# Nine neighbours gathered instead of eight, sixteen one-hot slots, layer norms applied on ScalarE, and a spread order

## The chip, the cores and the metric

One Trainium2 chip, one of its cores. The metric is device microseconds of one execution, the median of the runs. An execution covers a graph layer and a mixture-of-experts layer over 8 batches of 1024 nodes with 128 features.

## The reference, cut to what matters

```python
# x: (8, 1024, 128) f32, adj: (8, 1024, 1024) int32
xs   = layernorm(x)
idx  = the 25 lowest column numbers j with adj[b, i, j] != 0      # top_k of -j
feats = xs[idx], absent ones -inf
agg  = feats.max over the 25;  if degree <= 25: agg = max(agg, 0)
x    = x + relu(concat([xs, agg]) @ W + b)
x2   = layernorm(x)
logits = x2 @ gate_w + gate_b;  top 2 of 16 experts, weights by softmax
x    = x + sum over the 2 experts of  w3_e( silu(x2 @ w1_e) * (x2 @ w2_e) ) * weight
```

## The kernel before, in words

**Stages.** A short start (weights, the first ranks, filling rows in DRAM), then 16 *chunks* of 512 nodes (`k`, two for each batch `b`; `h` is 0 or 1, the half of the batch), then the experts' 144 tiles of 128 rows, then a combination. The change touches the chunks only; the expert stage keeps its code.

**A chunk.** For each node the neighbours are numbered by rank 1 to 25 in the order of their columns. Ranks 1 to `SG` (8) are *gathered*: VectorE looks up the column of each rank in the row of ranks (`find_members`, one `max_index` call, which is MATCH_VALUE_LOAD and FIND_INDEX8, for each 128 nodes), works out row numbers (`neighbour_rows`), GpSimd issues one indirect DMA for each tile of 128 nodes and each rank (`gather`), and VectorE takes their maximum (`near_reduce`, tile 0 to 3 at the slots `REDUCED`). Ranks 9 to 25, `S` = 17 of them, are *slots*: for slot `s` a 128x4096 f16 one-hot matrix (column number of rank `SG+s+1` against the 1024 candidates) is multiplied with the features, which are kept as a high and a low f16 part: 16 matmuls of 128x512 into one PSUM bank (`slot_product`), then VectorE takes the running maximum (`take_max`). A one-hot is made by VectorE in one comparison, or, for the slots `ACT_SLOTS`, by ScalarE in four passes of 128x2048 (`distances`, two of Abs, and `finish_onehot`, two of Relu).

**Preparing and finishing.** While chunk `k` runs its slots, chunk `k+1` is prepared (`make_member`, `count_members` with a scan, `rank_members`, a DMA transpose of the ranks on SyncE's queue, `find_members`, `neighbour_rows`; for a new batch also `ln1_stats`, `root1`, `ln1_apply`, `hi_part`, `lo_part` and `store_features`, which writes the normalized features to DRAM, from where the gathers read), and chunk `k-1` is finished (`transpose_xs`, `transpose_near`, `agg_merge`, `gnn_product`, `gnn_out`, `ln2_stats`, `root2`, `ln2_apply`, `transpose_x2`, `logit_product`, `logits_out`, and once for each batch, in the chunk with h = 0, `route_first`, `route_product`, `route_second`). After the routing GpSimd scatters the batch's rows to the experts' places (`scatter`, 16 indirect DMAs).

**What sets the order.** All of it is written out by hand. Each engine has a function `slots` that goes through the slots `s` of one chunk and calls the pieces at fixed slots (`MEMBER_AT`, `FIND_AT`, `ROWS_AT`, `PAY_AT`, `LOGIT_AT`, `REDUCED`). VectorE takes its slot's pieces first and then makes the one-hot for slot `s + AHEAD` (3 ahead) and takes the maximum of slot `s`. ScalarE makes the distances four slots ahead and finishes three ahead. The one-hots lie in a ring of `NRING` = 5 SBUF buffers and 5 PSUM banks; before one is written anew, the product that read it must be done (`reused_after`).

GpSimd goes batch by batch: wait for the stored features, gather the 4 tiles of the chunk with h = 0, gather tiles 0 to 2 of the chunk with h = 1 (after its `nb_row` is there), `scatter` of the batch before, gather tile 3, then a signal `s_sent` that the scatter has landed, on which `ln2_apply` and `route_second` of VectorE wait. Tile `i` of a chunk goes into the same buffer `near[:, i]` as that of the chunk before, so a gather waits until `near_reduce` has read it (`s_red`).

Of the kernel before, what the change touches and what calls it, by code (L numbers as in the profile page):

```python
# [19 lines left out]
def build(nc, x, adj, W, bias, gate_w, gate_b, w1, w2, w3, out):  # L20
# [30 lines left out]
    assert SCALE * np.sqrt(C - 1) < 65504 and HALVES == 2 and SG == 8  # L51
# [25 lines left out]
    with ctx:  # L77
# [13 lines left out]
        wanted = sb("wanted", [P, SG], f16)  # L91
        found = sb("found", [P, CT, SG], u32)
# [5 lines left out]
        halves = sb("halves", [P, SG // 2, C], f32)  # L98
# [15 lines left out]
        std1 = sb("std1", [P, 3, NB], f32)  # L114
        stats2 = sb("stats2", [P, CT, 6], f32)
        mv2 = sb("mv2", [P, CT, 2], f32)
        std2 = sb("std2", [P, 3, CT], f32)
# [97 lines left out]
        s_std1 = sem("std1_done")  # L215
        s_hi = sem("hi_part_done")
# [11 lines left out]
        s_pay2 = sem("pay_second_done")  # L228
# [82 lines left out]
        LN2_VAR, LN2 = 3, 4  # L311
        HALF = 2
# [7 lines left out]
        def _(sp):  # L320
# [25 lines left out]
            def store_features(b):  # L346
                sp.wait_ge(s_ln1, LN1 * (b + 1))
                sp.dma_start(feat[ds(b * FEAT, N), :].rearrange("(t p) c -> p t c", p=P), xs[:, :, :])\
                    .then_inc(s_feat, 16)
# [107 lines left out]
        def _(pool):  # L457
# [23 lines left out]
            iota(wanted[:, :], [[1, SG]], 1, 0)  # L481
# [23 lines left out]
            def scatter(b):  # L505
                pool.wait_ge(s_pos, b + 1)
                pool.wait_ge(s_pay2, 2 * (b + 1))
# [53 lines left out]
        def _(act):  # L561
# [23 lines left out]

            def hi_part(k, b):
                act.wait_ge(s_ln1, LN1 * (b + 1))
                wait(act, s_slot, S * (k - 1))
                act.activation(xparts[:, 0, :, 0, :], xs[:, :, :], ACT.Copy).then_inc(s_hi, 1)
# [25 lines left out]
            def slots(k, b, h, prep, fin):  # L615
                for s in range(S):
                    if fin and s == 1:
                        evac_xs(k - 1)
                    if fin and s == PAY_AT[h]:
                        root2(k - 1)  # L620
                    if fin and s == LOGIT_AT[h] - 1:
                        second_pay(k - 1, 1 - h)
                        evac_x2(k - 1)
                    if prep and h and s == 7:
                        root1(b + 1)
                    if prep and h and s == 9:
                        hi_part(k + 1, b + 1)
                    if prep and not h and s == 9:
# [7 lines left out]
            root1(0)  # L636
            hi_part(0, 0)
# [9 lines left out]
            second_pay(NCHUNK - 1, 1)  # L647
# [48 lines left out]
        def _(dve):  # L696
# [17 lines left out]
            def find_members(k, i):  # L714
                dve.wait_ge(s_ranked, CT * k + i + 1)
                dve.nop(nofuse=True)
                last = dve.max_index(found[:, i, :], wanted[:, :], member[:, i, :])  # L717
                if i == CT - 1:
                    last.then_inc(s_top, 1)

            def neighbour_rows(k, h):

                degree = running[:, :, N - 1]
                dve.tensor_tensor(valid[:, :, :], wanted[:, :].unsqueeze(1).broadcast_to([P, CT, SG]),
# [6 lines left out]
                dve.scalar_tensor_tensor(out=valid[:, :, :], in0=found[:, :, :], scalar=-float(N), in1=valid[:, :, :],  # L731
# [8 lines left out]
            def near_reduce(k, b, h, i):  # L740
# [5 lines left out]
                if i == 0:  # L746
                    wait(dve, s_nt, k)
                dve.wait_ge(s_floor, k + 1)
                dve.scalar_tensor_tensor(out=near_max[:, i, :], in0=halves[:, 0, :], scalar=floor[:, h, i:i + 1],
                                         in1=halves[:, 1, :], op0=ALU.max, op1=ALU.max).then_inc(s_red, 1)  # L750
# [21 lines left out]
            def ln1_apply(k, b):  # L772
# [3 lines left out]
                wait(dve, s_xt, k - 1)  # L776
                wait(dve, s_parts, k)
                wait(dve, s_feat, 16 * b)
# [54 lines left out]
            def ln2_apply(k, b, h):  # L833
# [4 lines left out]
                dve.tensor_scalar(pay[:, :, h, :, C], pay[:, :, h, :, C], float(2 * N), None, ALU.add)  # L838
                dve.wait_ge(s_ln2, LN2 * (k + 1))
                for t in range(CT):  # L840
                    last = dve.tensor_scalar(pay[:, 0, h, t, 0:C], x1[:, CT * k + t, :], mv2[:, t, 0:1],  # L841
                                             std2[:, 2, t:t + 1], ALU.subtract, ALU.mult)
                last.then_inc(s_pay, 1)
# [118 lines left out]
            def slots(k, b, h, prep, fin):  # L962
                fb = b if h else b - 1
                batch_of[0] = b + h
                for s in range(S):
                    if prep and s in MEMBER_AT:
                        make_member(k + 1, MEMBER_AT.index(s))
                        count_members(k + 1, MEMBER_AT.index(s))
# [3 lines left out]
                    if fin and s == 2:  # L972
                        agg_merge(k - 1, 1 - h)
                    if fin and s == 4:
                        gnn_out(k - 1, fb, 1 - h)
                    if prep and s == ROWS_AT:
                        neighbour_rows(k + 1, 1 - h)
                    if fin and s == PAY_AT[h] - 1:
                        ln2_stats(k - 1)
                    if fin and s == PAY_AT[h]:  # L980
                        ln2_apply(k - 1, fb, 1 - h)
                    if s in REDUCED:
                        near_reduce(k, b, h, REDUCED.index(s))
                    if prep and h and s == 6:
                        ln1_stats(k + 1, b + 1)
                    if prep and h and s == 8:
                        ln1_apply(k + 1, b + 1)
                    if fin and s == LOGIT_AT[h]:
                        logits_out(k - 1, 1 - h)
                    if fin and h == 0 and s == 9:  # L990
                        route_first(fb)
                    if prep and h and s == 10:
                        lo_part(b + 1)
                    if fin and h == 0 and s == 12:
                        route_second(fb)
# [19 lines left out]
            ln1_apply(0, 0)  # L1015
# [15 lines left out]
            ln2_apply(NCHUNK - 1, B - 1, 1)  # L1031
# [69 lines left out]
        def _(pe):  # L1101
# [64 lines left out]
            def slots(k, b, h, prep, fin):  # L1166
                fb = b if h else b - 1
                for s in range(S):
                    if fin and s == 1:
                        transpose_xs(k - 1, fb, 1 - h)  # L1170
                    if fin and s == 2:
                        transpose_near(k - 1)
                    if fin and s == 4:
                        gnn_product(k - 1, 1 - h)
                    if fin and s == LOGIT_AT[h] - 1:
# [3 lines left out]
                    if fin and h == 0 and s == 11:  # L1179
# [83 lines left out]
```

## Time and profile before

| | us |
|---|---|
| median of 3 runs | 1450.34 (1449.03 to 1451.09) |
| the profiled execution, its own time | 1450.21 |
| its span, first to last instruction | 1448.5 |

| engine | busy us | share of the span |
|---|---|---|
| TensorE, matmuls | 1256.0 | 87% |
| TensorE, weight loads | 714.8 | 49% |
| VectorE | 1101.1 | 76% |
| ScalarE | 1035.3 | 71% |
| GpSimd | 975.9 | 67% |

The span is what one execution took on the chip between its first and last instruction; the 1.7 us beside it belong to the execution and not to an instruction. Busy shares are means over stages with different limits. Indirect DMAs that GpSimd issues count as its busy time while it works on their descriptors; the 0.30 us that stand between two of them in the trace do not. The mean granted clock of TensorE was 0.96 of full speed.

### The profile page before, as it was taken

Reading aid. Unit: us, or ns where it says so; the run is one execution under the profiler, and the core shown is the slowest. Engines: PE = TensorE matmul, PEld = TensorE weight load, DVE = VectorE, ACT = ScalarE, POOL = GpSimd, SP = SyncE. Lnnn points to the kernel's source line nnn. Section 1 sums busy time; section 2 is a strip of 40 time slices with the busy share of each in tenths; the row PEclk is TensorE's granted clock in tenths of the full one; section 3 lists DMA queues with packets and bytes.
Section 4 is the critical chain, followed back from the end, with each engine's and each line's share of the span. In section 5 each row is a group of like instructions: output and inputs, shape, how many; then the busy total and the mean of one; then the engine's idle time right before and its main releaser. Section 6 shows DMA issues by size and latency. Waiting matters only on the chain.

```text
span 1448.5 us, 25523 instructions
## 1 busy us (share of the span) xinstructions
PE 1256.0 (87%) x6928; PEld 714.8 (49%) x6929; DVE 1101.1 (76%) x2157; ACT 1035.3 (71%) x980; POOL 975.9 (67%) x949
## 2 busy tenths in 40 slices
PE   0998999789979997999799979997999859999970
PEld 0344444344434443444344434443444459999960
DVE  7879697969796978797788878886876555555549
ACT  0996889588959895988689778967898335555540
POOL 1677648774878477848784877587667158887870
PEclk9999999999999999999999999998999969999995
DMA  9635242523252334323432423242262113333339
GB/s 263 158 78 140 58 114 65 136 65 93 66 134 63 98 86 114 85 76 89 111 85 77 117 83 92 71 121 78 56 188 79 24 46 97 97 93 87 90 88 322
DMA packets 178978, 147.92 MB, mean 102 GB/s; under 512 B 85080, under 2 KB 157152, under 8 KB 178912
## 3 DMA queue, kind: packets, MB, share of 16 engines
q1 hardware_dynamic: 145376, 91.56, 23.7%
q0 software_dynamic: 25088, 51.50, 12.5%
q10 hardware_dynamic: 8448, 4.20, 1.0%
q14 instruction: 50, 0.41, 0.1%
q8 instruction: 16, 0.26, 0.1%
HBM read 97.80 MB, written 32.59 MB: 90 GB/s over the span
## 4 chain that ended last, share of the span: by engine, by line
PE 33%; DVE 27%; issue 24%; ACT 5%; SPq 4%; POOL 3%; DMA 2%; DVEq 1%; POOLq 0%; ACTq 0%
PE slot L1113 25%; PE slot L1211 4%; DVE agg L806 4%; DVE onehot L796 3%; ACT onehot L571 3%; DVE shared L712 2%; DVE shared L700 2%; POOL pair_rows L552 2%; ACT onehot L579 2%; DVE halves L742 1%; SPq L405 1%; DVE onehot L1091 1%; DVE found L717 1%; DVE onehot L1096 1%; SPq L409 1%
## 5 line engine op out<-in xcount | busy, mean ns | idle before, releaser
L1113 PE MATMUL slot<-onehot,xparts 128*128 128x512 f16 x4352 | 970.8, 384 | 49.5 <-DVE onehot L796 49.0
L500 POOL DMA_INDIRECT near<-feat,nb_row x512 | 628.2, 1227 | 315.2 <-issue 156.1
L1113 PEld LDWEIGHTS slot<-onehot,xparts 128*128 128x128 f16 x4352 | 429.3, 99 | 558.6 <-issue 73.7
L579 ACT ACTIVATE onehot<-onehot,one 128x2048 f16<-128x2048 f16 x224 | 434.7, 1988 | 0.0
L806 DVE TENSOR_TENSOR agg<-slot,agg 128x512 f32<-128x512 f32 x256 | 175.4, 685 | 154.6 <-PE slot L1113 153.2
L571 ACT ACTIVATE onehot<-shared,slot_bias 128x2048 f16<-128x2048 f16 x112 | 217.7, 1991 | 38.0 <-PE slot L1113 26.2
L571 ACT ACTIVATE onehot<-rank_t,slot_bias 128x2048 f16<-128x2048 f16 x112 | 217.6, 1990 | 26.3 <-PE slot L1113 26.1
L511 POOL DMA_INDIRECT dispatched<-pay,pos_i x128 | 164.4, 1284 | 78.2 <-DVEq L902 39.5
L552 POOL DMA_INDIRECT pair_rows<-onehot,pair_i x144 | 142.9, 992 | 35.9 <-POOL pair_i L543 23.9
L1211 PE MATMUL slot<-onehot,xs 128*128 128x128 f32 x1152 | 157.1, 280 | 2.6 <-DVE xs L1048 2.4
L707 DVE TENSOR_TENSOR_SCAN shared<-shared 128x1024 f16<-128x1024 f16 x64 | 146.6, 2291 | 2.2
L1211 PEld LDWEIGHTS slot<-onehot,xs 128*128 128x128 f32 x1152 | 142.5, 195 | 5.4 <-ACT onehot L657 3.0
L662 ACT ACTIVATE onehot<-slot 128x256 f32<-128x256 f32 x144 | 55.1, 383 | 84.8 <-PE slot L1211 83.5
L1054 DVE TENSOR_TENSOR onehot<-slot,onehot 128x256 f32<-128x256 f32 x144 | 61.1, 424 | 71.0 <-PE fin_ps L1220 34.3
L796 DVE TENSOR_SCALAR onehot<-shared 128x4096 f16<-128x4096 f16 x80 | 97.9, 1225 | 7.2 <-DMA shared<-shared 6.1
L796 DVE TENSOR_SCALAR onehot<-rank_t 128x4096 f16<-128x4096 f16 x80 | 98.1, 1227 | 0.1
L1048 DVE COPY xs<-shared 128x512 f32 x144 | 63.3, 440 | 31.2 <-issue 27.2
L717 DVE FIND_INDEX8 found<-wanted,shared 128x8 uint32<-128x1024 f16 x64 | 77.9, 1219 | 0.0
L584 ACT ACTIVATE std<-std 128x8 f32<-128x8 f32 x8 | 1.7, 208 | 98.4 <-DVE std L769 98.4
L700 DVE TENSOR_SCALAR shared<-adj_in 128x1024 f16<-128x1024 int32 x64 | 47.2, 738 | 17.7 <-issue 14.7
L1143 PE MATMUL fin_ps<-ident,pay 128*128 128x128 f32 x64 | 14.0, 357 | 44.9 <-DVE pay L841 44.9
L657 ACT ACTIVATE onehot<-slot 128x128 f32<-128x128 f32 x144 | 39.2, 273 | 18.7 <-PE slot L1197 18.6
(141 smaller groups left out, 947.2 us busy)
## 6 DMA issues: line engine op xcount, KB each, us to landing
adj_in<-in_adj SPq DMA_DIRECT2D x64, 512.0 KB, 4.0
onehot<-dispatched SPq DMA_DIRECT2D x144, 64.5 KB
near<-feat,nb_row POOLq DMA_INDIRECT x512, 3.0
shared<-pair_rows SPq DMA_DIRECT2D x16, 512.0 KB, 6.0
xin<-in_x SPq DMA_DIRECT2D x8, 512.0 KB, 3.9
feat<-fill SPq DMA_DIRECT2D x4, 1024.0 KB
feat<-xs SPq DMA_DIRECT2D x8, 512.0 KB, 3.2
shared<-in_L_ffn_w SPq DMA_DIRECT2D x2, 2048.0 KB, 12.7
```

Of the source, the lines that this page charges most:

```text
L500: pool.indirect_dma_start(out=near[:, i, c, :], out_offset=None, in_=feat[:, :], in_offset=bass.IndirectOffsetOnAxis(ap=nb_row[:, h, i, c: ...
L511: pool.indirect_dma_start(out=dispatched[:, :], out_offset=bass.IndirectOffsetOnAxis(ap=pos_i[:, c, t:t + 1].bitcast(u32), axis=0), in_=pa ...
L552: pool.indirect_dma_start(out=pair_rows[:, :], out_offset=bass.IndirectOffsetOnAxis(ap=pair_i[:, u:u + 1].bitcast(u32), axis=0), in_=yd[:, ...
L571: act.activation(onehot[:, ring(h, s), part], rank_t[h][:, part], ACT.Abs, bias=slot_bias[:, s:s + 1]).then_inc(s_dist, 1)
L579: last = act.activation(part, part, ACT.Relu, bias=one[:, 0:1], scale=-1.0)
L700: dve.tensor_scalar(member[:, i, :], adj_in[:, i, :], 0.0, None, ALU.not_equal).then_inc(s_member, 1)
L707: dve.tensor_tensor_scan(running[:, i, :], member[:, i, :], member[:, i, :], 0.0, ALU.add, ALU.max)\
L717: last = dve.max_index(found[:, i, :], wanted[:, :], member[:, i, :])
L796: dve.tensor_scalar(onehot[:, ring(h, s), :], rank_t[h], float(SG + s + 1), None, ALU.is_equal)\
L806: dve.tensor_tensor(agg[:, h, :], bank[ring(h, s)][:, :], agg[:, h, :], ALU.max).then_inc(s_max, 1)
L1113: last = pe.matmul(bank[r][:, :], xparts[:, h, j, part_, :], onehot[:, r, j * CH:(j + 1) * CH], start=(j == 0 and part_ == 0), stop=(j == ...
L1211: last = pe.matmul(bank[2 + u % 2][:, c * P:(c + 1) * P], w_tile[:, u % 2, c * P:(c + 1) * P], xd_t[:, u % 2, :], start=True, stop=True)
```

## The change

One rank more is gathered and one slot less is multiplied: `SG` = 9, `S` = 16. As `max_index` looks up eight values, each tile now takes two calls (ranks 1 to 8 and 9 to 16, of which only 9 is used), and `near_reduce` has a fourth step. The ring has four buffers and banks, `ACT_SLOTS` has six entries. The two layer norms are applied by ScalarE (Identity with a scale and a bias per node, the bias -mean/std from VectorE) and the second writes both copies of a row at once. VectorE makes the one-hot of `s + AHEAD` first in each slot, and the other pieces are put at slots further apart. The scatter goes between tiles 1 and 2 of the second chunk, and `s_sent` before tile 3.

```diff
-    SG = 8
+    SG = 9
+    LOOKED = 16
-    NRING = 5
+    NRING = 4
     AHEAD = 3
-    ACT_SLOTS = (1, 3, 6, 8, 11, 13, 16)
+    ACT_SLOTS = (1, 4, 7, 9, 12, 15)
-    REDUCED = (3, 7, 11, 15)
-    MEMBER_AT, FIND_AT, ROWS_AT = (0, 2, 4, 6), (1, 3, 5, 7), 8
-    PAY_AT, LOGIT_AT = (5, 8), (8, 11)
+    COUNT_AT, FIND_AT, ROWS_AT = (0, 2, 5, 9), (1, 3, 7, 10), 11
+    REDUCED = (4, 8, 12, 15)
+    MERGE_AT, GNN_AT = 3, 6
+    ROOT2_AT, SCALE2_AT, PAY_AT, X2_AT, LOGIT_AT, LOGITS_AT = 7, (8, 10), (9, 12), (10, 13), (12, 14), (12, 15)
+    LN1_AT, ROOT1_AT, SCALE1_AT, XS_AT, HI_AT, LO_AT = 8, 9, 10, 11, 12, 14
+    ROUTE_AT, POSITIONS_AT = 13, 15
...
@@ gpsimd slots
                     for i in range(CT):
                         gather(k, h, i)
-                    for i in range(CT - 1):
-                        gather(k + 1, 1, i)
+                    gather(k + 1, 1, 0)
+                    gather(k + 1, 1, 1)
                     if fin:
                         scatter(b - 1)
-                    gather(k + 1, 1, CT - 1)
+                    gather(k + 1, 1, 2)
                     if fin:
                         pool.wait_ge(s_scat, 16 * 2 * NB * b)
                         pool.sem_inc(s_sent, 1)
+                    gather(k + 1, 1, 3)
@@ scalar
+            def apply1(k, b):
+                act.wait_ge(s_ln1, LN1 * (b + 1))
...
+                for t in range(NB):
+                    last = act.activation(xs[:, t, :], xin[:, t, :], ACT.Identity, bias=std1[:, 3, t:t + 1],
+                                          scale=std1[:, 2, t:t + 1])
+                last.then_inc(s_xs, 1)
...
-            def second_pay(k, h):
-                act.wait_ge(s_pay, k + 1)
-                act.activation(pay[:, 1, h, :, 0:C], pay[:, 0, h, :, 0:C], ACT.Copy).then_inc(s_pay2, 1)
+            def apply2(k, h):
+                act.wait_ge(s_ln2, LN2 * (k + 1))
+                act.wait_ge(s_col, k + 1)
+                for t in range(CT):
+                    last = act.activation(pay[:, :, h, t, 0:C], x1[:, CT * k + t, :].unsqueeze(1).broadcast_to([P, 2, C]),
+                                          ACT.Identity, bias=std2[:, 3, t:t + 1], scale=std2[:, 2, t:t + 1])
+                last.then_inc(s_pay, 1)
@@ vector
-                last = dve.max_index(found[:, i, :], wanted[:, :], member[:, i, :])
+                for p in range(0, LOOKED, 8):
+                    last = dve.max_index(found[:, i, p:p + 8], wanted[:, p:p + 8], member[:, i, :])
...
+                dve.tensor_tensor(near_max[:, i, :], halves[:, 0, :], near[:, i, 8, :], ALU.max).then_inc(s_red, 1)
...
-                for t in range(NB):
-                    last = dve.tensor_scalar(xs[:, t, :], xin[:, t, :], mv1[:, t, 0:1], std1[:, 2, t:t + 1],
-                                             ALU.subtract, ALU.mult)
-                last.then_inc(s_ln1, 1)
+                dve.scalar_tensor_tensor(out=std1[:, 3, :], in0=mv1[:, :, 0], scalar=-1.0, in1=std1[:, 2, :],
+                                         op0=ALU.mult, op1=ALU.mult).then_inc(s_ln1, 1)
...
@@ vector slots
                 for s in range(S):
+                    ahead = s + AHEAD
+                    if ahead < S:
+                        make_onehot(k, h, ahead)
+                    elif prep:
+                        make_onehot(k + 1, 1 - h, ahead - S)
...
-                    ahead = s + AHEAD
-                    if ahead < S:
-                        make_onehot(k, h, ahead)
-                    elif prep:
-                        make_onehot(k + 1, 1 - h, ahead - S)
                     take_max(k, h, s)
```

In the chunk functions of TensorE, `transpose_near` stands ahead of slot 3 (was 2), `gnn_product` ahead of 5 (was 4), `transpose_x2` ahead of 10 or 13 for h = 0 or 1 (was 7 or 10), `logit_product` ahead of 12 or 14 (was 8 or 11), `route_product` ahead of 14 (was 11). `store_features` now waits for ScalarE's `s_xs`.

## Rows read from the trace of the kernel before

**Rows 1.** The page's head line.
```profile
span 1448.5 us, 25523 instructions
```

**Rows 2.** Busy time of each engine in one steady batch (instruction counts in brackets).
```profile
455.75:596.00 140.25, 129.10 (x633) 62.38 (x632) 115.56 (x213) 113.83 (x69) 99.60 (x81) 0.98 0.34 92
```

**Rows 3.** Who waited for whom, whole span: total us, times, longest.
```profile
POOL near L500 <- DVE nb_row L735: 104.9, 7, 17.7
...
PE fin_ps L1143 <- DVE pay L841: 44.9, 16, 5.5
...
DVE halves L742 <- DMA near<-feat,nb_row: 1.6, 2, 1.0
```

**Rows 4.** Timeline of TensorE, chunk with h = 1: start, us, what.
```profile
537.56 17.43 PE L1113 MATMUL slot<-onehot,xparts 128*128 128x512 f16 x80
556.68 3.62 PE L1113 MATMUL slot<-onehot,xparts 128*128 128x512 f16 x16 [1.70 <-DVE onehot L796]
565.80 1.11 PE L1143 MATMUL fin_ps<-ident,pay 128*128 128x128 f32 x4 [5.50 <-DVE pay L841]
566.71 5.36 PE L1113 MATMUL slot<-onehot,xparts 128*128 128x512 f16 x16
```

**Rows 5.** Timeline of GpSimd, one batch and what bounds it.
```profile
460.40 0.94 POOL L500 DMA_INDIRECT near<-feat,nb_row  x1 [0.30 <-issue]
...
496.19 0.94 POOL L500 DMA_INDIRECT near<-feat,nb_row  x1 [14.33 <-DVE nb_row L735]
...
526.40 1.96 POOL L500 DMA_INDIRECT near<-feat,nb_row  x1 [0.31 <-issue]
...
559.53 0.96 POOL L500 DMA_INDIRECT near<-feat,nb_row  x1 [0.30 <-DMA dispatched<-pay,pos_i]
...
568.12 1.76 POOL L500 DMA_INDIRECT near<-feat,nb_row  x1 [0.30 <-issue]
572.42 0.94 POOL L500 DMA_INDIRECT near<-feat,nb_row  x1 [2.54 <-DMA feat<-xs]
...
621.18 0.94 POOL L500 DMA_INDIRECT near<-feat,nb_row  x1 [0.30 <-issue]
636.45 0.94 POOL L500 DMA_INDIRECT near<-feat,nb_row  x1 [14.33 <-DVE nb_row L735]
```

**Rows 6.** Timeline of VectorE in the same batch.
```profile
456.13 0.90 DVE L700 TENSOR_SCALAR shared<-adj_in 128x1024 f16<-128x1024 int32 x1
...
460.71 1.22 DVE L717 FIND_INDEX8 found<-wanted,shared 128x8 uint32<-128x1024 f16 x1
...
495.08 0.24 DVE L735 TENSOR_SCALAR nb_row<-valid,feat_end 128x32 int32<-128x32 f32 x1
...
525.32 2.29 DVE L707 TENSOR_TENSOR_SCAN shared<-shared 128x1024 f16<-128x1024 f16 x1
```

**Rows 7.** Groups by line, whole span: busy us, mean ns of one, idle before them.
```profile
L500 POOL DMA_INDIRECT near<-feat,nb_row x512 | 628.2, 1227 | 315.2 <-issue 156.1 <-DVE nb_row L735 104.9 <-DMA feat<-xs 51.1
L579 ACT ACTIVATE onehot<-onehot,one 128x2048 f16<-128x2048 f16 x224 | 434.7, 1988 | 0.0
...
L806 DVE TENSOR_TENSOR agg<-slot,agg 128x512 f32<-128x512 f32 x256 | 175.4, 685 | 154.6 <-PE slot L1113 153.2 <-DVE tile_i L917 0.2
...
L796 DVE TENSOR_SCALAR onehot<-rank_t 128x4096 f16<-128x4096 f16 x80 | 98.1, 1227 | 0.1
...
L662 ACT ACTIVATE onehot<-slot 128x256 f32<-128x256 f32 x144 | 55.1, 383 | 84.8 <-PE slot L1211 83.5 <-issue 1.3
...
L780 DVE TENSOR_SCALAR xs<-xin,mv,std 128x128 f32<-128x128 f32 x64 | 17.1, 361 | 0.3
```

**Rows 8.** First gather of GpSimd, and VectorE's first slot of chunks 2 and 14.
```profile
41.74 2.18 POOL L500 DMA_INDIRECT near<-feat,nb_row  x1 [36.26 <-DMA feat<-xs]
...
177.06 0.66 DVE L803 COPY agg<-slot 128x512 f32<-128x512 f32 x1
...
1022.04 0.66 DVE L803 COPY agg<-slot 128x512 f32<-128x512 f32 x1
```

More of the change, by code:

```diff
@@ L310, in build @@
         LN1_VAR, LN1 = 3, 5
-        LN2_VAR, LN2 = 3, 4
-        HALF = 2
+        LN2_VAR, LN2 = 3, 5
+        HALF = 3
         RC_A, RC_B = 11, 6
@@ L584, in root1 @@
                 act.activation(std1[:, 1, :], std1[:, 0, :], ACT.Sqrt).then_inc(s_std1, 1)
+            def apply1(k, b):
+                act.wait_ge(s_ln1, LN1 * (b + 1))
+                wait(act, s_xt, k - 1)
+                wait(act, s_parts, k)
+                wait(act, s_feat, 16 * b)
+                for t in range(NB):
+                    last = act.activation(xs[:, t, :], xin[:, t, :], ACT.Identity, bias=std1[:, 3, t:t + 1],
+                                          scale=std1[:, 2, t:t + 1])
+                last.then_inc(s_xs, 1)
             def hi_part(k, b):
-                act.wait_ge(s_ln1, LN1 * (b + 1))
+                act.wait_ge(s_xs, b + 1)
                 wait(act, s_slot, S * (k - 1))
@@ L618, in slots @@
                         evac_xs(k - 1)
+                    if fin and s == ROOT2_AT:
+                        root2(k - 1)
                     if fin and s == PAY_AT[h]:
-                        root2(k - 1)
-                    if fin and s == LOGIT_AT[h] - 1:
-                        second_pay(k - 1, 1 - h)
+                        apply2(k - 1, 1 - h)
+                    if fin and s == X2_AT[h]:
                         evac_x2(k - 1)
-                    if prep and h and s == 7:
+                    if prep and h and s == ROOT1_AT:
                         root1(b + 1)
-                    if prep and h and s == 9:
+                    if prep and h and s == XS_AT:
+                        apply1(k + 1, b + 1)
+                    if prep and h and s == HI_AT:
                         hi_part(k + 1, b + 1)
-                    if prep and not h and s == 9:
+                    if prep and not h and s == HI_AT:
                         second_chunk(k + 1)
@@ L636, in _ @@
             root1(0)
+            apply1(0, 0)
             hi_part(0, 0)
@@ L646, in _ @@
             root2(NCHUNK - 1)
-            second_pay(NCHUNK - 1, 1)
+            apply2(NCHUNK - 1, 1)
             evac_x2(NCHUNK - 1)
@@ L730, in neighbour_rows @@
                 dve.wait_ge(s_top, k + 1)
-                dve.scalar_tensor_tensor(out=valid[:, :, :], in0=found[:, :, :], scalar=-float(N), in1=valid[:, :, :],
+                dve.scalar_tensor_tensor(out=valid[:, :, :], in0=found[:, :, 0:SG], scalar=-float(N), in1=valid[:, :, :],
                                          op0=ALU.add, op1=ALU.mult).then_inc(s_rows, 1)
@@ L770, in ln1_stats, with ln1_scale @@
                     .then_inc(s_ln1, 1)
-            def ln1_apply(k, b):
+            def ln1_scale(b):
                 dve.wait_ge(s_std1, b + 1)
@@ L831, in ln2_stats, with ln2_scale @@
                 dve.tensor_scalar(std2[:, 0, :], mv2[:, :, 1], EPS, None, ALU.add).then_inc(s_ln2, 1)
-            def ln2_apply(k, b, h):
+            def ln2_scale(k, b, h):
                 dve.wait_ge(s_std2, k + 1)
@@ L836, in ln2_apply @@
                 dve.wait_ge(s_sent, b + 1)
[L838 to L843, printed above, removed]
+                dve.tensor_scalar(pay[:, :, h, :, C], pay[:, :, h, :, C], float(2 * N), None, ALU.add).then_inc(s_col, 1)
+                dve.wait_ge(s_ln2, LN2 * k + LN2_VAR + 1)
+                dve.scalar_tensor_tensor(out=std2[:, 3, :], in0=mv2[:, :, 0], scalar=-1.0, in1=std2[:, 2, :],
+                                         op0=ALU.mult, op1=ALU.mult).then_inc(s_ln2, 1)
             def logits_out(k, h):
@@ L965, in slots @@
                 for s in range(S):
-                    if prep and s in MEMBER_AT:
-                        make_member(k + 1, MEMBER_AT.index(s))
-                        count_members(k + 1, MEMBER_AT.index(s))
+                    ahead = s + AHEAD
[3 more added lines that the diff above has]
+                        make_onehot(k + 1, 1 - h, ahead - S)
+                    if fin and s == MERGE_AT:
+                        agg_merge(k - 1, 1 - h)
+                    if fin and s == GNN_AT:
+                        gnn_out(k - 1, fb, 1 - h)
+                        ln2_stats(k - 1)
+                    if fin and s == SCALE2_AT[h]:
+                        ln2_scale(k - 1, fb, 1 - h)
+                    if prep and h and s == LN1_AT:
+                        ln1_stats(k + 1, b + 1)
+                    if prep and h and s == SCALE1_AT:
+                        ln1_scale(b + 1)
+                    if prep and s in COUNT_AT:
+                        make_member(k + 1, COUNT_AT.index(s))
+                        count_members(k + 1, COUNT_AT.index(s))
                     if prep and s in FIND_AT:
@@ L971, in slots @@
                         find_members(k + 1, FIND_AT.index(s))
[L972 to L975, printed above, removed]
                     if prep and s == ROWS_AT:
                         neighbour_rows(k + 1, 1 - h)
[L978 to L981, printed above, removed]
                     if s in REDUCED:
                         near_reduce(k, b, h, REDUCED.index(s))
[L984 to L988, printed above, removed]
+                    if fin and s == LOGITS_AT[h]:
                         logits_out(k - 1, 1 - h)
-                    if fin and h == 0 and s == 9:
+                    if fin and h == 0 and s == ROUTE_AT:
                         route_first(fb)
-                    if prep and h and s == 10:
+                    if prep and h and s == LO_AT:
                         lo_part(b + 1)
-                    if fin and h == 0 and s == 12:
+                    if fin and h == 0 and s == POSITIONS_AT:
                         route_second(fb)
@@ L1014, in _ @@
             ln1_stats(0, 0)
-            ln1_apply(0, 0)
+            ln1_scale(0)
             dve.wait_ge(s_const, N_CONST)
@@ L1030, in _ @@
             ln2_stats(NCHUNK - 1)
-            ln2_apply(NCHUNK - 1, B - 1, 1)
+            ln2_scale(NCHUNK - 1, B - 1, 1)
             logits_out(NCHUNK - 1, 1)
@@ L1170, in slots @@
                         transpose_xs(k - 1, fb, 1 - h)
-                    if fin and s == 2:
+                    if fin and s == MERGE_AT:
                         transpose_near(k - 1)
-                    if fin and s == 4:
+                    if fin and s == GNN_AT - 1:
                         gnn_product(k - 1, 1 - h)
-                    if fin and s == LOGIT_AT[h] - 1:
+                    if fin and s == X2_AT[h]:
                         transpose_x2(k - 1, 1 - h)
@@ L1178, in slots @@
                         logit_product(k - 1)
-                    if fin and h == 0 and s == 11:
+                    if fin and h == 0 and s == POSITIONS_AT - 1:
                         route_product(fb)
```

31 lines of the change are left out of this document (15 added, 16 removed).

## The prediction

> **What bounds the kernel now.** I read the page's head first [rows 1], then the busy times of one whole batch (two chunks) [rows 2], because the page's shares mix the chunks with the expert stage, which the change leaves alone. In 140.25 us TensorE is busy 129, VectorE 116, ScalarE 114, GpSimd 100: four engines close together, none full. The granted clock there is 0.98. The list of waits [rows 3] says who is late: GpSimd waits for VectorE's row numbers (104.9 us), TensorE for VectorE's normalized rows (44.9 us), while VectorE hardly ever waits for a gather (1.6 us). So gathers are not late now, and GpSimd's idle time costs nothing.
>
> TensorE's timeline shows where a batch loses time [rows 4]. At full speed 80 matmuls take 17.43 us, of which about 0.17 is the last one draining: 0.2157 us each, 3.45 us for a slot. In the chunk with h = 1 TensorE stands 1.70 us before a one-hot and 5.50 us before `transpose_x2`, and the slot that follows takes 5.36 us instead of 3.6 (after the pause the clock is granted at its lower level, 1.2 GHz). The pieces that VectorE does ahead of its one-hot, and `ln2_apply` right before the transpose, cause this. Two slots' products are 6.9 us of a batch.
>
> Then GpSimd's timeline [rows 5]; here the point lies. From 496.19 to 568.12 + 1.76 + 0.30 = 570.18 it works through 24 gathers, 16 scatters and 8 gathers (tile 3) without a pause: 48 in 73.99 us. From 572.42 to 621.18 + 0.94 + 0.30 = 622.42 there are 32 in 50.00 us. Together 80 indirect DMAs in 124.0 us, 1.55 us each. The pauses between are 14.33 and 2.54 us, less the usual 0.30 each. The page's busy 100 of 140 hides this: 0.30 us between two DMAs is never available. GpSimd's true load is 124 of 140.
>
> **What the change does, engine by engine, per batch.**
>
> *GpSimd.* 8 more gathers, 88 DMAs. What one costs has two bounds. An undisturbed one is 0.94 + 0.30 = 1.24 us, as at 460.40 [rows 5], where VectorE runs FIND_INDEX8 at 460.71 [rows 6]. The one at 526.40 takes 1.96 us while the scan of 525.32 to 527.61 runs [rows 5, 6], so the difference between 1.24 and the mean 1.55 is what VectorE's scans and one-hots add. The change leaves their number per batch (20 one-hots by VectorE, 8 scans). If the delay belongs to those, 8 more gathers are 9.9 us and the load 133.9; if each DMA keeps its mean, 12.4 us and 136.4. But the 17 us of pause, in which VectorE's operations hit nobody, are filled too: the delay was 124.0 - 80 x 1.24 = 24.8 us over 124 busy of 140, so up to 27.9 when GpSimd is always busy: 88 x 1.24 + 27.9 = 137.0. I take 137.0; the ends are 133.9 and 137.0 for the load itself.
>
> The Trainium skill ("SBUF — State Buffer", section "SBUF: two separate sides") says that a GpSimd that writes DMA descriptors is locked out of a shared port while VectorE runs an operation in a two-port performance mode, and blocks until that has ended. The trace agrees for the one-hots and shows the same beside a scan (1.96 us); it shows nothing of the kind beside FIND_INDEX8 (0.94 us).
>
> *TensorE.* 32 slots: 110.4 us. Finishing work stays (two chunks, about 4 us each by the difference of rows 2 to 34 slots: 129.1 - 117.3 = 11.8 us, with the slower clock in it). About 119 to 122 us, without waits.
>
> *VectorE.* Added: 8 more lookups at 1.22 + 0.08 (9.8 to 10.4 us); 8 more maxima over 128x128, by the nearest row (0.361, [rows 7]) 2.9 us at most, 2.3 by the distance of overlapping ones; small scalings 0.5 us. Removed: two maxima of 0.685 (1.3 us), `ln1_apply` and two `ln2_apply`, 16 tiles of 0.27 to 0.36 us (4.3 to 5.8). One-hots unchanged (10 a chunk). 115.6 + 7 = 123 us busy. Below 137.
>
> *ScalarE.* Two one-hots less: 2 x 4 x 1.9 = 15.2 us. Added: 16 applications. The trace has no activation with two per-node operands; from below the nearest is 0.383 us for 128x256 [rows 7], from above I allow twice that. I take 0.5 for each of the 8 of 256 columns and 0.4 for each of the 8 of 128: 7.2 us, less 1.2 for the copies that go. 113.8 - 15.2 + 6 = 104.6 us.
>
> The Trainium skill ("ScalarE: Activation LUTs", section "What ACT_TABLE_LOAD costs") gives 186 ns + 0.833 per element and 93 ns for each such operand, 585 and 479 ns, overlapping by 93. The sum would be 7.0 instead of 7.2 us, and as ScalarE does not bound the batch the total stays.
>
> So the load order turns over: GpSimd 137, VectorE 123, TensorE about 120, ScalarE 105. The stalls of rows 4 go (6.9 us and the clock after them), the two slots go, but the batch can't be shorter than GpSimd's 137.0.
>
> **Does GpSimd run without pause?** It must get its row numbers and features early enough, and the buffers. I lay VectorE's order on a clock that starts at slot 0 of the chunk with h = 0. Now VectorE reaches `nb_row` 39.2 us after its first piece (456.13 to 495.32, [rows 6]). After: three one-hots more before it (3.4), four lookups (4.9), three maxima (1.8), two steps of reduction (0.6), minus `ln2_apply` (1.1) and the 0.24 of waiting: 48.7 us. The last gather of the batch before lands before VectorE's reduction of tile 3 (1.8 us) and its last maximum (0.6), and a landing comes about 2 us after its issue ends (an estimate, by the scatter's landing at 559.5). So GpSimd starts the four tiles of this chunk 5 us before the clock's zero; 36 DMAs at 1.55 end at 50.8. The row numbers are there at 48.7: 2 us to spare, no pause. That is the narrow place, as `neighbour_rows` moved from slot 8 to 11. The features of the next batch are stored at about 50 us of the chunk with h = 1, some 15 us before GpSimd asks. The scatter needs the positions at about 60 and comes at 78. Its landing, on which `s_sent` hangs: the row at 559.53 shows GpSimd's queue passing that wait while the gathers written ahead of it in the program are still being worked off, so moving the signal makes no wait.
>
> What is late instead: VectorE reaches the reduction of tile 2 in the chunk with h = 1 at about 115 and that of tile 3 at about 125 of 137, while the gathers land at about 120 and 134. VectorE stands there for about 12 us in all, TensorE then for 5 to 8 us at `transpose_xs` (it waits for `logits_out`, which is behind the reduction in slot 15), and after it some slots run at the lower clock; that lies under VectorE's 123 us.
>
> TensorE's and ScalarE's ring: with four buffers `distances` of slot s + 4 waits for product s instead of s - 1. From its end ScalarE needs 4 x 1.9 = 7.6 us, TensorE needs the one-hot 10.4 us later. 2.8 us to spare; `apply2` (2.0) stands in that gap, so `transpose_x2`, which asks right after slot 9 or 12, waits some 2 us. Covered by GpSimd's 137; bare it would be 4 us a batch.
>
> **The sum.** Chunks 2 to 13, six batches, took 1022.04 - 177.06 = 845.0 us [rows 8]. After: 6 x 137.0, minus 2.4 for the first of them, which begins with GpSimd early: 819.6. Gain 25.4. Before chunk 2: the first gather stays at 41.7 (it waits for DMAs of the start). Then 36 DMAs of 1.57 end at 98.3, VectorE reduces and begins chunk 1 at 102.7, chunk 1 is 61.8 us (GpSimd not late, VectorE 61, TensorE 59 and waits), and slot 0's copy comes 4 us later: 168.5 instead of 177.1, gain 8.6. The last batch is now TensorE's (15 slots more light, 127 us to its end) and becomes GpSimd's: no preparation there, fewer scans, 132; no gain, no loss. After the last slot `apply2` is slower than before by about 0.7 and runs at the low clock: 1.5 lost. The profiled execution's own 1450.2 - 25.4 - 8.6 + 1.5 = 1417.7; it lies 0.1 us under the median of the runs, so 1418 for the median.
>
> **Rivals.** The time as a function of GpSimd-or-other batch time T is 1418 + 7 (T - 137), from six batches and the last.
> 1. *GpSimd bounds at 134 to 138.5* (above): 1397 to 1428. Chance 0.62, own range 1400 to 1430.
> 2. *The row numbers come late.* If VectorE's slots 0 to 11 take over 51 us (it waits for ScalarE's root, or for products at the lower clock), GpSimd pauses again, and the batch is 137 plus the delay, e.g. 3 us: 1439. Against it the 2 us to spare, for it that each estimate has 3%. Range 1428 to 1445. Chance 0.15.
> 3. *GpSimd is disturbed less and others bound* (VectorE 123 plus its hops, TensorE 120 plus waits): T about 131: 1376. Only if 1.24 us held for nearly all DMAs. Chance 0.08.
> 4. *Slower: the second lookup disturbs GpSimd.* One mechanism: FIND_INDEX8 blocks descriptor writing as the scan does, in a lookup's whole 1.22 us. 8 more times up to 1.2 us, T = 137 + up to 9.8: up to 1487; slower than now from 4.6 us on (0.6 us a lookup). The 0.94 us at 460.40 speaks against it. Chance 0.07.
> 5. *Slower: the ring of four.* TensorE waits before each of the 12 ScalarE slots of a batch; from 120 us it decides at 1.4 us a slot (T = 137) and makes the kernel slower from 1.8 on (T = 141.6). Against it the 2.8 us to spare. At 2 us, 144: 1467. Chance 0.03.
> 6. *Gain and loss cancel*, T about 141.6: 1450, the change moves the bound and nothing else. Chance 0.05.
>
> Within 0.2% (2.9 us) is about what a measurement of this kernel can tell from no change. Faster: 1, 2, 3 and a bit of the rest, 0.86; same 0.04; slower 0.10. Range for 8 in 10: 1400 to 1440, which takes in case 1 and most of case 2.
>
> **What the profile after would show.** GpSimd's waits for `nb_row` and for the stored features nearly gone, its DMAs 88 a batch with a distance of 1.55; VectorE's wait for gathers (1.6 us before) about 80 us, in tiles 2 and 3 of chunks with h = 1; slot 0 copies two chunks apart by 137; TensorE's pause at `transpose_x2` 2 us, and one before `transpose_xs` of 5 to 8 us in chunks with h = 0, with the clock lower after it. Wrong if GpSimd still pauses for `nb_row`, if its distance leaves 1.50 to 1.58, or if TensorE waits in numbers for ScalarE's one-hots.

## The result, and the profile after

The changed kernel takes 1463.66 us (median of 7 runs, 1457.77 to 1467.84) against 1450.09 for the kernel before in the same comparison: ratio 1.0093, 95% interval 1.007 to 1.0117. It is slower by 0.9%; forecast was 1418 and a gain.

The head of the page and one steady batch of the kernel after (between slot 0 of two chunks with h = 0), against [rows 1, 2]; columns as there:

```profile
span 1465.7 us, 25245 instructions
...
464.50:607.80 143.30, 125.79 (x602) 60.63 (x600) 122.87 (x222) 104.66 (x75) 105.44 (x90) 0.94 0.35 94
```

The busy times of VectorE (122.9) and ScalarE (104.7) are what was forecast, 123 and 104.6. The batch is not: 143.3 us. No engine is near it. The whole loss is in waits, and the granted clock fell from 0.98 to 0.94. Who waits for whom, whole span, against [rows 3]:

```profile
DVE agg L831 <- PE slot L1135: 115.0, 29, 6.4
...
PE fin_ps L1165 <- ACT pay L630: 88.6, 16, 9.1
...
POOL near L506 <- DVE nb_row L763: 74.0, 7, 11.0
...
PE fin_ps L1177 <- DVE sel L906: 27.1, 8, 4.2
...
PE fin_ps L1157 <- DVE agg L785: 20.5, 8, 3.1
...
DVE halves L770 <- DMA near<-feat,nb_row: 7.9, 4, 5.0
```

The third and the last row refute the forecast of a GpSimd that never pauses: it still waits for row numbers, 74.0 us in seven batches, over 10 us each, and VectorE waits for gathers only 7.9 us in all, where about 80 were forecast. The other rows tell what took their place: TensorE stands before three finishing pieces (`transpose_x2` L1165, `route_product` L1177, `gnn_product` L1157), and VectorE stands for products.

The timeline of TensorE in the chunk with h = 1 and, first row, at the route product of the chunk before, against [rows 4]:

```profile
517.76 0.23 PE L1177 MATMUL fin_ps<-sel,tri 128*128 128x128 f16 x1 [3.24 <-DVE sel L906]
...
588.29 1.12 PE L1165 MATMUL fin_ps<-ident,pay 128*128 128x128 f32 x4 [8.87 <-ACT pay L630]
589.20 5.94 PE L1135 MATMUL slot<-onehot,xparts 128*128 128x512 f16 x16
```

ScalarE in the same chunk, in the order of its queue:

```profile
571.54 3.88 ACT L586 ACTIVATE onehot<-onehot,one 128x2048 f16<-128x2048 f16 x2
579.30 3.18 ACT L600 ACTIVATE xs<-xin,std 128x128 f32<-128x128 f32 x8 [3.88 <-DVE std L806]
582.39 3.88 ACT L578 ACTIVATE onehot<-rank_t,slot_bias 128x2048 f16<-128x2048 f16 x2
586.17 2.06 ACT L630 ACTIVATE pay<-x,std 128x256 f32 x4
588.14 1.04 ACT L607 ACTIVATE xparts<-xs 128x1024 f16<-128x1024 f32 x1
589.09 3.88 ACT L586 ACTIVATE onehot<-onehot,one 128x2048 f16<-128x2048 f16 x2
592.87 0.57 ACT L636 ACTIVATE xs_t<-fin_ps 128x512 f32<-128x512 f32 x1
```

And VectorE, which lies behind TensorE and then has nothing to do:

```profile
578.70 0.16 DVE L865 SCALAR_TENSOR_TENSOR std<-mv,std 128x4 f32<-128x4 f32 x1
...
579.01 0.17 DVE L806 SCALAR_TENSOR_TENSOR std<-mv,std 128x8 f32<-128x8 f32 x1
...
587.82 1.22 DVE L821 TENSOR_SCALAR onehot<-shared 128x4096 f16<-128x4096 f16 x1
595.18 0.69 DVE L831 TENSOR_TENSOR agg<-slot,agg 128x512 f32<-128x512 f32 x1 [6.14 <-PE slot L1135]
```

Read together: TensorE has finished product 12 at 579.4 and wants `transpose_x2`. VectorE, two to three slots behind, gives the scale of the second norm at 578.9 and of the first at 579.2. ScalarE, in order, has stood since 575.4 at `apply1` (slot 11 of its list), does it until 582.4, then the distances of slot 15 until 586.2, and only then `apply2`. So TensorE stands 8.87 us, its next slot takes 5.94 us, and VectorE, at 589.0 through with all it has, waits 6.14 us for product 13. The clock was granted at 0.58 on the mean in that slot (the lower level, 1.2 GHz, for most of it):

```profile
588.20:595.00 6.80, 6.71 (x21) 3.13 (x22) 0.83 (x1) 5.24 (x5) 4.55 (x5) 0.58 0.17 48
```

The row numbers of GpSimd, against the 14.33 us of [rows 5]:

```profile
510.48 1.17 POOL L506 DMA_INDIRECT near<-feat,nb_row  x1 [9.62 <-DVE nb_row L763]
```

The slot 0 copies of chunks 2 and 14, against [rows 8]: six batches in 859.6 us, 143.3 each, before 140.8.

```profile
178.12 0.67 DVE L828 COPY agg<-slot 128x512 f32<-128x512 f32 x1
...
1037.69 0.67 DVE L828 COPY agg<-slot 128x512 f32<-128x512 f32 x1
```

### The profile page after: what moved, and what is told of

Read it like the earlier page. It is cut to its first block, busy times and chain, and to the rows that moved or that the text cites. A ratio compares the mean times of both kernels' runs of the same rounds, so it can differ in the third digit from the quotient of the medians.

```text
span 1465.7 us, 25245 instructions
## 1 busy us (share of the span) xinstructions
PE 1221.0 (83%) x6672; PEld 698.1 (48%) x6673; DVE 1160.2 (79%) x2229; ACT 962.6 (66%) x1028; POOL 1023.3 (70%) x1013
## 4 chain that ended last, share of the span: by engine, by line
PE 33%; DVE 29%; issue 19%; SPq 6%; POOL 6%; ACT 3%; DMA 3%; DVEq 1%; POOLq 0%; ACTq 0%
PE slot L1135 24%; DVE onehot L821 7%; PE slot L1233 3%; DVE agg L831 3%; POOL near L506 3%; DVE found L745 3%; DVE shared L727 2%; SPq L411 2%; DVE halves L770 2%; SPq L415 1%; DVE shared L739 1%; ACT pay L630 1%; ACT xs L600 1%; POOL dispatched L517 1%; DVE onehot L1113 1%
## 5 line engine op out<-in xcount | busy, mean ns | idle before, releaser
L1135 PE MATMUL slot<-onehot,xparts 128*128 128x512 f16 x4096 | 934.6, 390 | 43.0 <-DVE onehot L821 38.7
L506 POOL DMA_INDIRECT near<-feat,nb_row x576 | 673.1, 1169 | 298.2 <-issue 173.7
L1135 PEld LDWEIGHTS slot<-onehot,xparts 128*128 128x128 f16 x4096 | 409.7, 101 | 536.1 <-issue 92.8
L586 ACT ACTIVATE onehot<-onehot,one 128x2048 f16<-128x2048 f16 x192 | 372.5, 1987 | 0.0
L578 ACT ACTIVATE onehot<-shared,slot_bias 128x2048 f16<-128x2048 f16 x96 | 186.9, 1994 | 124.9 <-PE slot L1135 114.6
L578 ACT ACTIVATE onehot<-rank_t,slot_bias 128x2048 f16<-128x2048 f16 x96 | 186.7, 1992 | 124.9 <-PE slot L1135 124.9
L831 DVE TENSOR_TENSOR agg<-slot,agg 128x512 f32<-128x512 f32 x240 | 163.1, 679 | 117.8 <-PE slot L1135 115.0
L745 DVE FIND_INDEX8 found<-wanted,shared 128x8 uint32<-128x1024 f16 x128 | 154.4, 1219 | 0.0
L1165 PE MATMUL fin_ps<-ident,pay 128*128 128x128 f32 x64 | 14.6, 369 | 88.6 <-ACT pay L630 88.6
L1165 PEld LDWEIGHTS fin_ps<-ident,pay 128*128 128x128 f32 x64 | 9.4, 184 | 96.1 <-ACT pay L630 96.1
L1219 PE MATMUL slot<-ident,onehot 128*128 128x128 f32 x144 | 40.1, 280 | 15.0 <-DVEq L983 9.1
```

What stands on the lines that cost most here:

```text
L506: pool.indirect_dma_start(out=near[:, i, c, :], out_offset=None, in_=feat[:, :], in_offset=bass.IndirectOffsetOnAxis(ap=nb_row[:, h, i, c: ...
L578: act.activation(onehot[:, ring(h, s), part], rank_t[h][:, part], ACT.Abs, bias=slot_bias[:, s:s + 1]).then_inc(s_dist, 1)
L586: last = act.activation(part, part, ACT.Relu, bias=one[:, 0:1], scale=-1.0)
L745: last = dve.max_index(found[:, i, p:p + 8], wanted[:, p:p + 8], member[:, i, :])
L831: dve.tensor_tensor(agg[:, h, :], bank[ring(h, s)][:, :], agg[:, h, :], ALU.max).then_inc(s_max, 1)
L1135: last = pe.matmul(bank[r][:, :], xparts[:, h, j, part_, :], onehot[:, r, j * CH:(j + 1) * CH], start=(j == 0 and part_ == 0), stop=(j == ...
```

## The experiments

Theory A: TensorE stands at finishing pieces because of where they lie in the hand-written order of three engines; VectorE then stands for products. Rivals: G, the forecast's (GpSimd's 88 DMAs bound the batch), and V (the amount of VectorE's work). "Batch" below is the mean of the six between the slot 0 copies of chunks 2 and 14. All times are medians of 4 to 6 runs; the kernel before took 1448.6 to 1449.3 beside them. Each ratio is to the kernel before, with its 95% interval; gains in us are against the changed kernel's 1463.66 unless said otherwise.

**1. The route product one slot later.**

```diff
-                    if fin and h == 0 and s == POSITIONS_AT - 1:
+                    if fin and h == 0 and s == POSITIONS_AT:
                         route_product(fb)
```

> Theory A (TensorE stands at finishing pieces placed by hand, because VectorE runs 2 to 3 slots behind; VectorE then stands for lack of a product): the changed kernel's TensorE waits 3.2 us a batch ahead of route_product for VectorE's sel, and VectorE afterwards 5.2 us for product 14. With route_product one slot later both go: 3.5 to 5 us a batch, 25 to 38 us in all, 1426 to 1440. Theory G (GpSimd's 88 DMAs a batch bound the kernel): no change, 1463 within 5. Theory V (only the amount of VectorE's work counts, its pauses are filled otherwise): no change.

Measured 1432.25 us, ratio 0.9876 (0.9852 to 0.9900), batch 137.7. TensorE's wait for `sel` (what VectorE's `route_first` gives to the route product) fell from 27.1 us to 4.2, once, after the last chunk. One slot's difference at one engine gives 31 us: A, as expected.

**2. The chain of the second norm earlier in chunks with h = 1.**

```diff
-    ... SCALE2_AT, PAY_AT, X2_AT, LOGIT_AT, ... = ... (8, 10), (9, 12), (10, 13), (12, 14), ...
+    ... SCALE2_AT, PAY_AT, X2_AT, LOGIT_AT, ... = ... (8, 9), (9, 10), (10, 12), (12, 14), ...
```

> In chunks with h = 1 the chain ln2_scale, apply2, transpose_x2 is taken one or two slots earlier, so that apply2 stands ahead of apply1 in ScalarE's queue. Theory A: TensorE's wait of 8.9 us before transpose_x2 falls to 1 to 3, a new one of about 2 us appears ahead of logit_product, VectorE's idle 8.6 us for products 13 and 14 falls to about 3: 5 us a batch, 1423 to 1433. Theory G and theory V: no change, 1463 within 5.

Measured 1412.47 us, ratio 0.9748 (0.9720 to 0.9775), batch 135.4. 11 us under the expected range's lower end. TensorE's timeline in the chunk with h = 1:

```profile
552.58 0.94 PE L1165 MATMUL fin_ps<-ident,pay 128*128 128x128 f32 x4 [3.10 <-ACT pay L630]
553.32 8.51 PE L1135 MATMUL slot<-onehot,xparts 128*128 128x512 f16 x32
561.74 1.06 PE L1171 MATMUL fin_ps<-gw,xs_t 128*128 128x16 f32 x8
```

The wait is 3.10 instead of 8.87 us and no new one came before `logit_product`. And GpSimd has hardly a pause left in the steady chunks: none for `nb_row` and, after the first gather, 7.1 us in three for the stored features. A second limit shows.

**3. One lookup instead of two.** The ninth gather repeats the eighth row.

```diff
-                for p in range(0, LOOKED, 8):
+                for p in (0,):
```

> The second max_index is left out; the ninth gather repeats the eighth row, so the maximum is over 8 neighbours and 16 slots, and the output lacks the ninth neighbour. GpSimd's DMAs stay 88 a batch. VectorE loses 8 x 1.2 = 9.7 us a batch. Theory A with V: VectorE's lag shrinks, its waits and TensorE's shrink with it: 10 to 13 us a batch, 1370 to 1395, with GpSimd then at its own 131 us a batch as the floor. Theory G: no change.

Measured 1418.96 us, ratio 0.9787 (0.9771 to 0.9804), batch 136.6: 45 us for 9.7 us a batch of VectorE's work, 78 if it had gone one to one. The expected range was missed by 24 us on the slow side. VectorE's busy time fell by 9.5 us a batch, the time by 6.7, since TensorE's wait for `apply2` stays at 83.8 us of 88.6. What fell are the waits for `sel` (27.1 to 19.8 us) and before `gnn_product` (20.5 to 9.0). So V holds in part (the lookups do cost, by putting VectorE behind), but the largest wait is not cured by less work.

**4. Eight gathers instead of nine.** Lookups and steps of the reduction stay.

```diff
-                for c in range(SG):
+                for c in range(8):
```

> The ninth gather is left out (80 DMAs a batch as in the kernel before), both lookups and all four steps of the reduction stay (the fourth reads neighbour 8 again), so the output lacks the ninth neighbour. Theory G: 8 DMAs at 1.24 to 1.55 us less, 10 to 12 us a batch, 1380 to 1395. Theory A and V: nothing waits for gathers, no change, 1463 within 5.

Measured 1455.69 us, ratio 1.0039 (1.0026 to 1.0053), batch 142.2: 8 us, not the 69 to 84 of theory G. In the kernel as changed, GpSimd does not bound the batch. A is right within half a per cent of the measured time, 2 us under the range it gave.

**5 and 6. Both moves, with nine gathers and with eight.** The edits of 1 and 2 together; for 6 also that of 4.

> Both moves together (route_product a slot later, the x2 chain of chunks with h = 1 earlier). Two limits are now in play. Theory F (with TensorE's waits gone, GpSimd's 88 DMAs at about 1.53 us each, 135 us a batch, are the floor; the run with the x2 chain alone had a batch of 135.4 and hardly a pause of GpSimd): nothing is gained over that run, 1405 to 1414. Theory A alone (TensorE's waits are what costs, no floor): the 5 us a batch of the route move come on top, 1375 to 1390.

> As the run with both moves, without the ninth gather (80 DMAs a batch; lookups and reduction steps stay, the ninth neighbour is missing from the output). Theory F: the floor goes from 135 to 124 us a batch, VectorE's 123 us busy with its 2.3 us at the loop's turn and hops takes over at 129 to 132: 1375 to 1395. Theory A alone: the same as with the ninth gather, within 5 us. In the changed kernel itself the same edit gave 8 us of 1464.

Measured 1406.43 us (0.9701, 0.9678 to 0.9724), batch 134.4, and 1370.13 us (0.9453, 0.9432 to 0.9474), batch 130.3. The route move, worth 31 us alone, is worth 6 on top of the other; leaving out 8 DMAs a batch, worth 8 us in the changed kernel, is worth 36 here. This is the floor F; experiment 6 lies 5 us under the range that F gave. Busy times of the kernel with both moves, 700 us of steady batches:

```profile
300.00:1000.00 700.00, 645.90 (x3131) 313.88 (x3130) 639.22 (x1139) 545.15 (x383) 560.92 (x457) 0.97 0.36 98
```

GpSimd: 560.92 us in 457 DMAs, 1.227 each, with the 0.30 between two 1.527 us; 88 of them are 134.4 us, the whole batch. Its waits over the same stretch hold nothing else:

```profile
POOL near L506 <- issue: 112.8, 370, 0.3
POOL dispatched L517 <- issue: 24.4, 80, 0.3
POOL near L506 <- DMA feat<-xs: 0.9, 3, 0.3
```

**7 and 8. Eight gathered and 17 slots, with the changed kernel's order and with both moves.** `SG` = 8, one lookup, three steps of the reduction, `NRING` = 5, the old `ACT_SLOTS`; everything else as changed.

```diff
-    SG = 9
-    LOOKED = 16
+    SG = 8
+    LOOKED = 8
-    NRING = 4
+    NRING = 5
-    ACT_SLOTS = (1, 4, 7, 9, 12, 15)
+    ACT_SLOTS = (1, 3, 6, 8, 11, 13, 16)
```

> The changed kernel with eight neighbours gathered, one lookup, 17 slots and five buffers as before, but with its order and with the layer norms on ScalarE: this parts the change in two. Theory A: the waits of TensorE at transpose_x2 (ScalarE's queue) and ahead of route_product stay, about 10 us a batch, though VectorE is less behind; TensorE's work is 125.5 us: a batch of 136 to 141, 1420 to 1455. Theory V (the ninth neighbour alone costs the time, order and layer norms are a gain): under 1410.

> Eight gathered and 17 slots with both moves: the order mended, without the ninth neighbour. TensorE's 125.5 us and waits of 5 to 7, VectorE about 112, GpSimd 124: a batch of 130 to 134, 1380 to 1405. If it is under the run with both moves and nine gathered, the ninth neighbour doesn't pay even with a good order; if it is over it, it does.

Measured 1398.82 us (0.9650, 0.9627 to 0.9672), batch 133.3, and 1372.78 us (0.9474, 0.9453 to 0.9495), batch 129.0. Run 7 lies where theory V put it (under 1410) and 21 us under A's range. It parts the change: the spread order with the layer norms on ScalarE is worth 50 us; the ninth neighbour costs 65, with all that this run takes back beside it (the second lookup, the slot less, the ring of four, the other `ACT_SLOTS`).

TensorE's wait for `apply2` is 34.5 us there instead of 88.6. The lookup alone does not explain it, for experiment 3 has one lookup too and still 83.8. ScalarE's queue in the chunk with h = 1, first in experiment 3, then in run 7:

```profile
554.74 3.19 ACT L600 ACTIVATE xs<-xin,std 128x128 f32<-128x128 f32 x8 [3.88 <-DVE std L806]
557.83 3.88 ACT L578 ACTIVATE onehot<-rank_t,slot_bias 128x2048 f16<-128x2048 f16 x2
...
544.21 3.17 ACT L600 ACTIVATE xs<-xin,std 128x128 f32<-128x128 f32 x8
547.29 2.06 ACT L630 ACTIVATE pay<-x,std 128x256 f32 x4
```

With the old `ACT_SLOTS` ScalarE makes no one-hot for slot 15, so the 3.9 us of `distances` between `apply1` and `apply2` are gone; and VectorE gives the scale for `apply1` at 542.9, 3.5 us before TensorE has finished product 12 (546.4), against 0.8 us in experiment 3. The wait in this chunk is 3.03 us, in experiment 3 8.31. So which slots ScalarE makes is a part of the 65 us; no run changed it alone.

Run 8 is 7 us under its expected range. It beats the kernel before by 5.3% and the changed one by 6.2%, and it is under run 5 by 34 us: even with the mended order the ninth neighbour does not pay. What costs there are the eight DMAs: experiment 6, with the second lookup, 16 slots and the ring of four but 80 DMAs, took 1370.13, about as long as run 8. Busy times and clock in run 8, over the same 700 us:

```profile
300.00:1000.00 700.00, 684.57 (x3431) 334.37 (x3430) 604.71 (x1084) 646.62 (x444) 561.47 (x435) 1.00 0.38 101
```

TensorE is busy for 98%, at a granted clock of 1.00 on the mean. GpSimd's 435 DMAs with 0.30 us between two fill 692 of the 700 us, so two engines are at their limit at once. What the four buffers alone cost in the changed kernel was not measured. TensorE waited for ScalarE's one-hots only 3.8 us in all, but ScalarE waited 239.5 us for products before it could begin `distances`, in run 7 with five buffers 16.2.

**9. Only `apply2` ahead in the queue.**

```diff
-    ... PAY_AT, ... = ... (9, 12), ...
+    ... PAY_AT, ... = ... (9, 11), ...
```

> Only PAY_AT for h = 1 goes from 12 to 11, which puts apply2 ahead of apply1 and of the distances in ScalarE's queue; VectorE's scaling, transpose_x2 and the rest stay. Theory Q (the queue position of apply2 alone makes the wait): TensorE's 8.9 us before transpose_x2 falls to 1 to 2, but evac_x2 keeps its place behind the one-hot of slot 15, so logit_product, ahead of slot 14, waits in its stead until about the time at which it ended before: the wait moves, 1450 to 1464. Theory R (it was the wait before transpose_x2 itself that cost, wherever the evacuation stands): as the run with the whole x2 chain, 1412 to 1420.

Measured 1473.98 us, ratio 1.0163 (1.0141 to 1.0186), batch 144.0: not faster, but 10 us slower, and 10 us over the range that Q gave. TensorE:

```profile
581.04 0.66 PE L1165 MATMUL fin_ps<-ident,pay 128*128 128x128 f32 x4 [1.96 <-ACT pay L630]
581.53 3.62 PE L1135 MATMUL slot<-onehot,xparts 128*128 128x512 f16 x16
593.11 1.89 PE L1171 MATMUL fin_ps<-gw,xs_t 128*128 128x16 f32 x8 [7.96 <-ACT xs_t L636]
```

The wait has moved by one slot with nearly its full size: `evac_x2` stands behind the one-hot of slot 15 and ends at 593.0 (593.4 in the changed kernel). Over the whole span the waits before `transpose_x2` and `logit_product` are 37.8 and 58.7 us; in the changed kernel they are 88.6 and 0.7. That is the mechanism of Q. These two waits are 7.2 us more than before in sum, and those for ScalarE's one-hots 3.8 more (7.6 us), which is about what the time rose by. Of the two edits of this chain's order only the one that moved scale, apply, transpose and evacuation together (experiment 2) took the stall away.

**10. The layer norms applied by VectorE, all else as changed.** `ln1_scale` and `ln2_scale` are followed by the tile operations there, `apply1` and `apply2` of ScalarE go.

```diff
-                        apply2(k - 1, 1 - h)
...
+                for t in range(CT):
+                    last = dve.tensor_scalar(pay[:, :, h, t, 0:C], x1[:, CT * k + t, :].unsqueeze(1).broadcast_to([P, 2, C]),
+                                             mv2[:, t, 0:1], std2[:, 2, t:t + 1], ALU.subtract, ALU.mult)
```

> The changed kernel with both layer norms applied by VectorE again (at the slots of ln1_scale and ln2_scale, the second writing both copies at once), all else as changed. VectorE has about 5 us a batch more, ScalarE 10 less. Theory A: transpose_x2 no longer waits behind ScalarE's apply1, the 8.9 us fall to 1 to 3, against VectorE's 5 us more: a batch of 138 to 141, 1430 to 1450. Theory V (VectorE's amount of work sets the time): 5 us a batch more than the changed kernel, 1495 to 1510.

Measured 1439.45 us, ratio 0.9938 (0.9913 to 0.9962), batch 140.0, inside A's range. VectorE, which has less idle time than ScalarE, gets more work, and the kernel is 24 us faster: V alone is out. TensorE's wait before `transpose_x2` is 19.9 us instead of 88.6; the waits for `sel` (44.9) and before `logit_product` (25.7) grew.

## Why the prediction was wrong, by its own steps

**The step that failed** is in "Does GpSimd run without pause?": the estimate that `transpose_x2` "waits some 2 us. Covered by GpSimd's 137; bare it would be 4 us a batch". In chunks with h = 0 it held (2.50 us), in chunks with h = 1 the wait is 8.87. The text laid VectorE's order on a clock only up to `nb_row`, and put ScalarE's `apply2` into the gap of the ring as if it stood there alone. It never named what is queued ahead of it in chunks with h = 1: `apply1`, which waits for a VectorE that is at slot 10 when TensorE has finished slot 12, and the `distances` of slot 15 behind it (3.9 us). The wait for `sel` it missed altogether, as its clock stopped before slot 13: in the trace VectorE ends `route_first` 57 us after it began slot 0, TensorE asks at 54. Experiments 1, 2 and 5 take these two places away and win 31, 51 and 57 us.

**Covered by GpSimd** failed with it. The cover would have been 137 us, the waits brought TensorE and VectorE to 143.3, so GpSimd paused again: the row numbers came 49 us after VectorE began slot 0, as estimated, but GpSimd, which had begun these 36 gathers 14 us before that point and not 5, was through at 40 and not at 50.8. No rival held this: rival 2 had late row numbers, but from VectorE's own work; rival 5 had TensorE waiting for ScalarE, but for one-hots. "Slower" had a chance of 0.10 for two mechanisms that both proved absent.

**GpSimd's load** was right in kind and in size, where it binds: 134.4 us for 88 DMAs in experiment 5, forecast 133.9 to 137.0. The forecast itself went by the upper end, 137.0. Eight DMAs more cost nearer to 1.24 us each than to 1.55: experiments 5 and 6, with the same work of VectorE, differ by 10.2 us a batch of GpSimd's time, 1.27 us for each. So most of the delay belongs to VectorE's operations and not to each DMA. The lookups add none that shows: with half of them left out (experiment 3) one DMA takes 1.234 us on the mean over the six batches, with all of them 1.184 in the changed kernel and 1.223 in experiment 5. So the first slower rival is out too. With T = 134.4 the forecast's formula gives 1400; measured 1406.

**The sum** was right in most of its parts: VectorE was busy for 122.9 us (forecast 123), ScalarE for 104.7 (104.6), and slot 0 of chunk 1 came at 107.5 (106.7). TensorE was busy for 125.8 us, not for 119 to 122, with the clock lower after its pauses. Slot 0 of chunk 2 came at 178.1 instead of 168.5, because the first chunk with h = 1 already has the wait before `transpose_x2` (9.02 us); in experiment 2 it came at 169.1, in experiment 1, which leaves that wait, at 177.5.

**The applications on ScalarE** take 0.587 us (128x256) and 0.480 (128x128), one by itself; as they overlap, four take 2.06 us and eight 3.18, so 0.515 and 0.398 each against the 0.5 and 0.4 taken. The figures of the Trainium skill ("ScalarE: Activation LUTs", section "What ACT_TABLE_LOAD costs"), 585 and 479 ns, agree with the trace's 587 and 480 ns to 2 ns.

**The claim that stalls of [rows 4] go** was half right. The wait for a VectorE one-hot is gone (10.1 us in six waits before, none after the start now). The order with the one-hot first is the likely reason; no run changed it alone. The wait before `transpose_x2` grew from 5.50 to 8.87 us.

## What to carry to other kernels

In an order written by hand over several in-order queues, carry the clock of the most loaded engine through the whole period and lay every hand-over on it, with all that stands ahead of it in the receiving queue; ScalarE, idle for 27% of the batch, delayed TensorE by what it waited for and by what stood ahead in its queue. Busy times that come out right say nothing of the period. And when one wait is taken away, look at once for the next wait in the same chain and for the next engine's floor: the route move was worth 31 us, or 6, and the eight DMAs 8 us, or 36, depending on which limit was in force.

## What was not expected of the hardware

GpSimd's time for one indirect DMA is not fixed, and neither is the delay that VectorE's work adds in a batch. Over the six batches from chunk 2 to 14, 80 DMAs with the 0.30 us between them took 123.7 us a batch in the kernel before and 127.3 in run 8, which has the same number of one-hots and scans in a batch shorter by 12 us; the mean durations are 1.239 and 1.294 us. How busy VectorE is does not explain it: it was busy for 87% of the batch in run 8, and for 91% in experiment 5, where one DMA took 1.223 us. What sets the delay stays open.

Pauses of TensorE cost twice: after 8.87 us idle the next slot took 5.94 us instead of 3.62, and after 3.10 us idle (experiment 2) two slots took 8.51 instead of 7.07; the granted clock from 552.50 to 556.20 us was 0.54 there.
